# Issuing the value stores and their placements from GpSimd's queue in a vision-transformer block

## The chip, the cores and the metric

The kernel runs on one core of a Trainium2 chip. The metric is the device time of one execution in microseconds (us). The core has a matrix engine (PE in the profile, with its weight loads as PEld), a vector engine (DVE), a scalar engine (ACT), GpSimd (POOL) and SyncE (SP), which here only issues DMAs. Each engine works through its own queue of instructions in order; engines wait for each other by semaphores.

## The reference

128 images of 3 x 64 x 64 pixels pass through a patch embedding, one attention block of 12 heads and one feed-forward block. Every image gives 16 patch tokens and one class token of width 192.

```python
w = einsum('po,eco->ecp', pinv, proj_weight)            # fold the resize into the patch weights
h = einsum('bcipjq,ecpq->bije', patches(x), w) + proj_bias
h = concatenate([cls_tok, h], axis=1)                   # 17 tokens per image
qkv = layernorm(h) @ w_qkv + b_qkv                      # 12 heads of 16
ctx = softmax(q @ k.T / sqrt(16)) @ v
h = h + ctx @ w_out + b_out
h = h + gelu(layernorm(h) @ in_weight.T + in_bias) @ out_weight
```

## The kernel before

The images go in 8 groups of 16 (`G = 8`, `GB = 16`), so 256 patch tokens and two tiles of 128 tokens per group. The order of each engine's work is written out by hand. In round `i` the engines attend over group `i` (two steps, `s0` and `s1`, of 8 images each), project q, k and v of group `i + 1`, embed group `i + 2` and run the feed-forward block of group `i - 1` and the rest of that of group `i - 2`.

The attention product with the values reads a block-diagonal arrangement `vbd` of the values: a token of the image sits in partition `h*17 + t` for head `h`. The value tile has tokens in its partitions, `v_tok`, so the values are moved through DRAM. `place_v(g)` does that in two parts. First it waits for DVE's value sum (`dve_val`) and issues one store of `v_tok` (128 x 2 x 192, 192 KB) to `v_dram[g]`. Then it waits until that store has landed (`v_stored`) and, from the third group on, until the products of group `g - 2` are done with the buffer (`pe_pv`), and issues 12 placements, one for each head of a half and each half. A placement reads 16 tokens of 16 images, 16 numbers each, and writes them to 16 partitions: 256 runs of 64 bytes, 16 KB. The product `pv(s0)` of group `g` waits until all 12 have landed (`v_in`). `values(g)` on DVE (L875) overwrites the single buffer `v_tok` and so waits for the store of the group before.

SP calls `place_v(0)` after the last weight loads and `place_v(i + 1)` at the end of each turn of its loop, behind the result store of group `i - 2` and the load of the pixels of group `i + 5`.

GpSimd computes the inverse root of the variance for both layer norms (`inverse_root`, L1071, written to `rstd`; "ln1" is ahead of attention, "ln2" ahead of the feed-forward block), adds the output bias to the embedded tokens (`hb_s`, L1087), and in round 0 computes the low parts of two weight matrices (L1091, L1094). In a round it does ln2 of group `i - 1`, then ln1 of group `i + 2`, then `hb_s` of that group. DVE's `normalise` (L825, `xn`) waits for each root, and everything that stands behind it in DVE's queue waits with it.

Of the kernel before, what the change touches and what calls it, by code (L numbers as in the profile page):

```python
# [21 lines left out]
P = 128  # L22
E = 192
EH = E // 2
HEADS, DK = 12, 16
HH = HEADS // 2
B, C, PIX = 128, 3, 256
OLD = 1024
NP, NT = 16, 17
GB = 16  # L30
G = B // GB
# [6 lines left out]
STEPS = GB // SB  # L38
# [11 lines left out]
def vit_tower(nc, xt, wt, pinvt, pbias, cls, wqkv, bqkv, bv, wout, bout, win, bin_, w2, ident, hmask, v_dram, vcls_dram,  # L50
              out_p, out_c):
    with ExitStack() as ctx:
        def sb(name, shape, dt=F32):
            return ctx.enter_context(nc.sbuf_tensor(name, shape, dt))
# [45 lines left out]
        vbd = sb("vbd", [HK, 2, GB, 2, EH])  # L100
# [15 lines left out]
        v_tok = spare[:, 0:2 * E].rearrange("p (t e) -> p t e", t=TILES)  # L116
# [45 lines left out]
        v_in = [sem("v_in0"), sem("v_in1")]  # L162
        v_stored, vcls_stored, vcls_in = map(sem, ("v_stored", "vcls_stored", "vcls_in"))
# [37 lines left out]
        @block.sync  # L201
        def _(sp):
            def load_x(g):
                if g >= XSLOTS:
                    sp.wait_ge(pe_embed, TILES * (g - XSLOTS + 1))
                sp.dma_start(x_s[:, g % XSLOTS], xt[g]).then_inc(x_in[g % XSLOTS], 16)

            for k in range(OC):
                sp.dma_start(wt_s[:, k], wt[:, k]).then_inc(w_in[k], 16)
                sp.dma_start(pinv_s[:, k], pinvt[:, k]).then_inc(w_in[k], 16)  # L210
            for r, src in enumerate((cls, pbias, bout, bv)):
                sp.dma_start(spread[:, r, :], src.partition_broadcast(P)).then_inc(spread_in, 16)
            load_x(0)
            sp.dma_start(wqkv_raw[:], wqkv).then_inc(wqkv_in, 16)
            load_x(1)
            load_x(2)

            def place_v(g):
                sp.wait_ge(dve_val, g + 1)
                sp.dma_start(v_dram[g].rearrange("(t p) e -> p t e", p=P), v_tok).then_inc(v_stored, 16)  # L220
                if g >= 2:
                    sp.wait_ge(pe_pv, STEPS * (g - 1))
                sp.wait_ge(v_stored, 16 * (g + 1))
                for h in range(HH):
                    for hf in range(2):
                        at = hf * EH + h * DK
                        sp.dma_start(vbd[h * NT:h * NT + NP, g % 2, :, hf, h * DK:(h + 1) * DK],
                                     v_dram[g].rearrange("(b t) e -> t b e", t=NP)[:, :, at:at + DK]
                                     ).then_inc(v_in[g % 2], 16)

            sp.wait_ge(pe_fold, 4)
            sp.dma_start(win_raw, win).then_inc(win_in, 16)
            load_x(3)
            load_x(4)

            sp.wait_ge(dve_cls_val, 1)
            sp.dma_start(vcls_dram, vcls[:]).then_inc(vcls_stored, 16)
            sp.wait_ge(pool_zero, 1)
            sp.wait_ge(vcls_stored, 16)
            for h in range(HH):  # L240

                sp.dma_start(vbd[h * NT + NP:h * NT + NT, :, :, :, h * DK:(h + 1) * DK].rearrange(
                    "p r b f d -> p (r b f) d"), vcls_dram.rearrange(
                        "i (f d) -> (i f) d", f=2)[:, h * DK:(h + 1) * DK].unsqueeze(0)).then_inc(vcls_in, 16)
            sp.wait_ge(act_w, 1)
            sp.wait_ge(dve_w, 1)
            for dst, src in ((wout_s[:], wout), (bin_s[:], bin_), (w2_raw, w2)):
                sp.dma_start(dst, src).then_inc(late_in, 16)
            place_v(0)
            for i in range(G + 2):  # L250
                if i >= 2:
                    sp.wait_ge(dve_out, TILES * (i - 1))
                    sp.dma_start(out_p[i - 2], os_[:, i % 2]).then_inc(out_done[i % 2], 16)
                if i + 5 < G:
                    load_x(i + 5)
                if i + 1 < G:
                    place_v(i + 1)
            sp.wait_ge(dve_out, TILES * G + 1)
            sp.dma_start(out_c, osc[:]).then_inc(out_done[2], 16)
            sp.wait_ge(out_done[0], 16 * (G // 2))  # L260
            sp.wait_ge(out_done[1], 16 * (G // 2))
            sp.wait_ge(out_done[2], 16)
# [805 lines left out]
        def _(pool):  # L1068
            def inverse_root(ln, n, what, at=0):
                pool.wait_ge(dve_ve, nth[what])  # L1070
                pool.tensor_tensor(rstd[:, ln, at:at + n], ve[:, ln, at:at + n], mhalf[:, 0:n],  # L1071
                                   ALU.pow).then_inc(pool_rstd, 1)

            pool.memset(vbd[:].rearrange("p r b f e -> p (r b f e)"), 0.0).then_inc(pool_zero, 1)
            pool.wait_ge(dve_init, 2)
            inverse_root(0, 1, ("cls", 0))
# [2 lines left out]
            for i in ITER:  # L1079
# [9 lines left out]
                if i == 0:  # L1089
                    pool.wait_ge(act_w, 2)  # L1090
                    pool.tensor_tensor(win_lo[:], win_raw[:, 0:2], win_hi[:, 0:2].bitcast(F32),  # L1091
                                       ALU.subtract).then_inc(pool_w, 1)
                    pool.wait_ge(act_w, 3)
                    pool.tensor_tensor(w2_s[:, :, 1], w2_raw, w2_s[:, :, 0].bitcast(F32),  # L1094
                                       ALU.subtract).then_inc(pool_w, 1)


# [43 lines left out]
```

## Time and profile before

| | |
|---|---|
| median of 3 runs | 227.96 us (227.78 to 228.13) |
| the profiled execution: its own time | 226.42 us |
| the profiled execution: span of its instructions | 224.6 us |
| PE busy | 211.1 us, 94% of the span |
| DVE busy | 152.6 us, 68% |
| ACT busy | 118.0 us, 53% |
| POOL busy | 32.5 us, 14%, 34 instructions |
| value stores issued by SP | 8, 192 KB each, median 3.0 us from issue to landing |
| placements issued by SP | 96, 16 KB each, median 2.0 us from issue to landing |

The profile is of one execution. The span runs from its first to its last instruction; the execution's own time is 1.8 us longer. "Idle before" behind a row is the time in which the engine did nothing just ahead of that instruction, with what ended it. SP's instructions are DMA issues and are shown as SPq; they are not counted as busy time, and the time beside such a row is that of issuing, not of moving the data.

### The profile page before, as it was taken

To read this page: it belongs to the slowest core of one execution; us is meant where nothing else is said; L and a number is where in the kernel's file an instruction comes from. 1 tells how busy PE (TensorE), PEld (TensorE's weight loads), DVE (VectorE), ACT (ScalarE), POOL (GpSimd) and SP (SyncE) were. 2 spreads that over 40 slices of the span, in tenths; PEclk is the share of its full clock that TensorE was granted. 3 is DMA by queue.
4 is the path that set the end of the run, shared out by engine and by line. 5 is a ranking of instruction groups with operands and counts; after the bars stand their busy time and mean duration, and the time that the engine had idled before them with its cause. 6 is when DMAs were issued, how large, how long until landed. Compare 5 with 4: busy or idle time off the path is not lost. (4 is left out here: it accounts for less than half of the span.)

```text
span 224.6 us, 5724 instructions
## 1 busy us (share of the span) xinstructions
PE 211.1 (94%) x2301; PEld 192.3 (86%) x2301; DVE 152.6 (68%) x379; ACT 118.0 (53%) x252; POOL 32.5 (14%) x34
## 2 busy tenths in 40 slices
PE   7999999775999999999999999999999999799994
PEld 3776999764888899999999999999999988689894
DVE  1004575898679877877787778777877777766634
ACT  2000417642065961696169616961696497276670
POOL 9001022291012001200120012001200100101000
PEclk9999999996799999999999999999999999999999
DMA  6999971627250131521230023002300122010001
GB/s 170 353 170 357 392 263 62 171 27 186 28 152 1 42 32 38 166 32 19 75 33 0 3 76 32 1 3 80 29 3 0 38 51 22 0 38 3 3 35 53
DMA packets 35226, 18.20 MB, mean 81 GB/s; under 512 B 27776, under 2 KB 32768, under 8 KB 35072
## 3 DMA queue, kind: packets, MB, share of 16 engines
q1 hardware_dynamic: 34832, 17.77, 30.6%
q8 instruction: 18, 0.29, 0.6%
q10 hardware_dynamic: 368, 0.07, 0.2%
q14 instruction: 8, 0.07, 0.1%
HBM read 14.56 MB, written 3.27 MB: 79 GB/s over the span
## 5 line engine op out<-in xcount | busy, mean ns | idle before, releaser
L1071 POOL TENSOR_TENSOR rstd<-ve,mhalf 128x2 f32<-128x2 f32 (+1 forms) x18 | 12.6, 702 | 175.0 <-DVE ve L819 175.0
L267 PE MATMUL d<-wf,x_s 128*128 128x192 f32 x168 | 30.8, 335 | 0.6 <-DVE wf L888 0.6
L665 ACT ACTIVATE xs<-xn 128x384 fp32r<-128x384 f32 (+1 forms) x18 | 9.1, 505 | 42.3 <-DVE xn L825 42.3
L923 DVE TENSOR_TENSOR gl_lo<-pinv_s,gl_hi 128x512 fp32r<-128x512 f32 (+1 forms) x26 | 17.7, 682 | 17.6 <-ACT gl_hi L681 17.6
L267 PEld LDWEIGHTS d<-wf,x_s 128*128 128x128 f32 x168 | 27.5, 193 | 2.1 <-issue 1.1
L267 PE MATMUL d<-xT,win_hi 128*128 128x256 f32 x138 | 26.2, 286 | 0.1
L267 PE MATMUL d<-w_s,gl_hi 128*128 128x384 f32 x90 | 21.5, 354 | 0.1
L267 PEld LDWEIGHTS d<-xT,win_hi 128*128 128x128 f32 x138 | 20.1, 188 | 1.3 <-ACT xT L661 0.3
L866 DVE TENSOR_SCALAR kbd<-kT,mask_s 96x544 f32<-96x544 f32 x48 | 20.4, 491 | 1.1 <-ACT kT L639 1.1
L267 PE MATMUL d<-xT,wqkv_hi 128*96 128x256 f32 (+1 forms) x90 | 19.3, 294 | 1.0 <-ACT xT L661 1.0
L677 ACT ACTIVATE pinv_s<-d,bin_s 128x256 f32<-128x256 f32 x46 | 19.1, 465 | 1.1 <-PE d L267 1.0
L622 ACT ACTIVATE pexp<-ssub 128x408 f32<-128x408 f32 x16 | 8.7, 544 | 20.1 <-DVE ssub L840 20.0
L267 PE MATMUL d<-xT,win_lo 128*128 128x256 f32 x92 | 18.2, 279 | 0.0
L267 PE MATMUL a_ps<-vbd,pT 102*32 102x96 f32 x480 | 13.7, 257 | 4.8 <-issue 3.8
L267 PEld LDWEIGHTS a_ps<-vbd,pT 102*32 102x32 f32 x480 | 10.3, 113 | 7.8 <-issue 5.2
L681 ACT ACTIVATE gl_hi<-pinv_s 128x512 fp32r<-128x512 f32 (+1 forms) x26 | 16.2, 624 | 0.8
L267 PEld LDWEIGHTS d<-w_s,gl_hi 128*128 128x128 f32 x90 | 15.2, 189 | 1.4 <-ACT gl_hi L681 0.6
L825 DVE TENSOR_SCALAR xn<-h_s,mv,rstd 128x192 f32<-128x192 f32 x16 | 14.4, 937 | 2.0 <-POOL rstd L1071 1.7
L626 ACT ACTIVATE pT<-a_ps 102x512 f32<-102x512 f32 x15 | 9.0, 597 | 12.6 <-PE a_ps L340 12.6
L267 PE MATMUL s_ps<-kbd,qT 96*32 96x102 f32 x512 | 15.1, 255 | 0.2 <-DVE kbd L866 0.2
L267 PEld LDWEIGHTS d<-xT,win_lo 128*128 128x128 f32 x92 | 14.1, 188 | 0.0
L267 PEld LDWEIGHTS s_ps<-kbd,qT 96*32 96x32 f32 x512 | 12.0, 109 | 1.9 <-issue 1.5
(138 smaller groups left out, 436.3 us busy)
## 6 DMA issues: line engine op xcount, KB each, us to landing
x_s<-xt SPq DMA_DIRECT2D x8, 768.0 KB, 5.9
wt_s<-wt SPq DMA_DIRECT2D x8, 288.0 KB, 5.1
v_dram<-wt_s SPq DMA_DIRECT2D x8, 192.0 KB, 3.0
vbd<-v_dram SPq DMA_DIRECT2D x96, 16.0 KB, 2.0
out_p<-wt_s SPq DMA_DIRECT2D x8, 192.0 KB, 1.9
wt_s<-win SPq DMA_DIRECT2D x1, 1152.0 KB, 9.8
pinv_s<-pinvt SPq DMA_DIRECT2D x8, 128.0 KB, 5.2
wqkv_raw<-wqkv SPq DMA_DIRECT2D x1, 864.0 KB, 12.6
```

The source lines that it names most:

```text
L267: return pe.matmul(out, lhsT, rhs, start=start, stop=stop)
L622: act.activation(pexp[:], ssub[:], ACT.Exp, scale=SCALE).then_inc(act_exp, 1)
L626: act.activation(pT[:, s % 2].rearrange("p a b q -> p (a b q)"), attn_bank(s)[0:HK, :], ACT.Copy).then_inc(act_pt, 1)
L665: return act.activation(xs[:, at:at + n, 0, :], xn[:, at:at + n, :], ACT.Copy)
L677: last = act.activation(raw[:, m * w:(m + 1) * w], src[:, m * w:(m + 1) * w], ACT.Gelu, bias=bin_s[:, c:c + 1])
L681: act.activation(gl[0][:, chunks[0]:chunks[0] + k, cols], raw[:, 0:k * w].rearrange("p (c n) -> p c n", c=k), ACT.Copy).then_inc(act_gh, 1)
L825: ins = dve.tensor_scalar(dst[:, t, :], src(t), mv[:, ln, t, 0:1], rstd[:, ln, t:t + 1], ALU.subtract, ALU.mult)
L866: ins = dve.tensor_scalar(kbd[:, :, :, h * NT:(h + 1) * NT].rearrange("p a b t -> p (a b) t"), kT[:].rearrange("p a (b t) -> p (a b) t", t ...
L923: dve.tensor_tensor(gl[1][:, at, cols], gl_raw[:, n % 2, 0:k * w].rearrange("p (c n) -> p c n", c=k), gl[0][:, at, cols].bitcast(F32), ALU ...
L1071: pool.tensor_tensor(rstd[:, ln, at:at + n], ve[:, ln, at:at + n], mhalf[:, 0:n], ALU.pow).then_inc(pool_rstd, 1)
```

## The change

`place_v` moves from SP's program to GpSimd's. Its waits, its store and its 12 placements stay word for word the same but for the issuing engine.

```diff
@@ SP
-            def place_v(g):
-                sp.wait_ge(dve_val, g + 1)
-                sp.dma_start(v_dram[g].rearrange("(t p) e -> p t e", p=P), v_tok).then_inc(v_stored, 16)
-                ...
@@
                 sp.dma_start(dst, src).then_inc(late_in, 16)
-            place_v(0)
             for i in range(G + 2):
@@
                     load_x(i + 5)
-                if i + 1 < G:
-                    place_v(i + 1)
@@ GpSimd
+            def place_v(g):
+                pool.wait_ge(dve_val, g + 1)
+                pool.dma_start(v_dram[g].rearrange("(t p) e -> p t e", p=P), v_tok).then_inc(v_stored, 16)
+                if g >= 2:
+                    pool.wait_ge(pe_pv, STEPS * (g - 1))
+                pool.wait_ge(v_stored, 16 * (g + 1))
+                for h in range(HH):
+                    for hf in range(2):
+                        at = hf * EH + h * DK
+                        pool.dma_start(vbd[h * NT:h * NT + NP, g % 2, :, hf, h * DK:(h + 1) * DK],
+                                     v_dram[g].rearrange("(b t) e -> t b e", t=NP)[:, :, at:at + DK]
+                                     ).then_inc(v_in[g % 2], 16)
@@ GpSimd's loop over i, at its end
+                if -1 <= i < G - 1:
+                    place_v(i + 1)
```

The first place is GpSimd's queue at the start, from the root of ln1 of group 1 on. Before it reads:

```order
L1071 TENSOR_TENSOR rstd<-ve,mhalf 128x2 [waits dve_ve]
L1087 TENSOR_TENSOR hb_s<-h_s,spread 128x384
L1071 TENSOR_TENSOR rstd<-ve,mhalf 128x2 [waits dve_ve]
L1087 TENSOR_TENSOR hb_s<-h_s,spread 128x384
L1091 TENSOR_TENSOR win_lo<-wt_s,win_hi 128x1536 [waits act_w]
L1094 TENSOR_TENSOR w_s<-wqkv_raw,w_s 128x6x192 [waits act_w]
```

With the change the same stretch of GpSimd's queue reads:

```order
L1055 TENSOR_TENSOR rstd<-ve,mhalf 128x2 [waits dve_ve]
L1084 TENSOR_TENSOR hb_s<-h_s,spread 128x384
L1060 DMA v_dram<-wt_s 128x2x192 [waits dve_val]
L1067 DMA vbd<-v_dram 16x16x16 [waits v_stored]
L1067 DMA vbd<-v_dram 16x16x16 x11
L1055 TENSOR_TENSOR rstd<-ve,mhalf 128x2 [waits dve_ve]
L1084 TENSOR_TENSOR hb_s<-h_s,spread 128x384
L1088 TENSOR_TENSOR win_lo<-wt_s,win_hi 128x1536 [waits act_w]
L1091 TENSOR_TENSOR w_s<-wqkv_raw,w_s 128x6x192 [waits act_w]
L1060 DMA v_dram<-wt_s 128x2x192 [waits dve_val]
L1067 DMA vbd<-v_dram 16x16x16 [waits v_stored]
```

The store of group 0 (`v_dram<-wt_s`), the wait for its landing and its 12 placements now stand between the root of group 1 and that of group 2, and those of group 1 stand behind both weight parts.

The second place is GpSimd's queue in a middle round. Before (an "x2" is the root of ln2 followed by that of ln1):

```order
L1071 TENSOR_TENSOR rstd<-ve,mhalf 128x2 [waits dve_ve] x2
L1087 TENSOR_TENSOR hb_s<-h_s,spread 128x384
L1071 TENSOR_TENSOR rstd<-ve,mhalf 128x2 [waits dve_ve] x2
L1087 TENSOR_TENSOR hb_s<-h_s,spread 128x384
L1071 TENSOR_TENSOR rstd<-ve,mhalf 128x2 [waits dve_ve] x2
```

And with the change:

```order
L1055 TENSOR_TENSOR rstd<-ve,mhalf 128x2 [waits dve_ve] x2
L1084 TENSOR_TENSOR hb_s<-h_s,spread 128x384
L1060 DMA v_dram<-wt_s 128x2x192 [waits dve_val]
L1067 DMA vbd<-v_dram 16x16x16 [waits v_stored,pe_pv]
L1067 DMA vbd<-v_dram 16x16x16 x11
L1055 TENSOR_TENSOR rstd<-ve,mhalf 128x2 [waits dve_ve] x2
L1084 TENSOR_TENSOR hb_s<-h_s,spread 128x384
```

Between `hb_s` of one round and the root of ln2 of the next there now stand 13 DMA issues and the wait for the store. SP keeps the pixel loads, the result stores and the weight loads, in their order, with nothing between them.

## Rows read from the trace of the kernel before

**Rows 1.** The page, busy time of the engines: us, share of the span, instructions.

```profile
PE 211.1 (94%) x2301; PEld 192.3 (86%) x2301; DVE 152.6 (68%) x379; ACT 118.0 (53%) x252; POOL 32.5 (14%) x34
```

**Rows 2.** One middle round by engine, from ln2's root to the next one.

```profile
core 0: us, PE busy (x) PEld busy (x) DVE busy (x) ACT busy (x) POOL busy (x), PEclk, DMA share, GB/s
108.19:130.58 22.39, 22.39 (x274) 21.13 (x273) 17.45 (x45) 13.85 (x29) 2.37 (x4) 1.00 0.16 28
```

**Rows 3.** Timeline of GpSimd in that round: start, duration, line, what.

```profile
108.19 0.70 POOL L1071 TENSOR_TENSOR rstd<-ve,mhalf 128x2 f32<-128x2 f32 x1 [13.67 <-DVE ve L819]
...
115.88 1.02 POOL L1087 TENSOR_TENSOR hb_s<-h_s,spread 128x384 f32<-128x384 f32 x1
```

**Rows 4.** Timeline of SP's queue: stores and placements of two groups.

```profile
40.98 0.43 SPq L220 DMA_DIRECT2D v_dram<-wt_s  x1
45.33 5.79 SPq L227 DMA_DIRECT2D vbd<-v_dram  x12
...
108.61 0.38 SPq L220 DMA_DIRECT2D v_dram<-wt_s  x1
110.67 5.72 SPq L227 DMA_DIRECT2D vbd<-v_dram  x12
```

**Rows 5.** The placements' line, L227: issue to landing.

```profile
DMA to landing us min/median/max: 1.7/2.0/3.2
```

**Rows 6.** Timeline of PE: the first product with the values.

```profile
52.86 1.51 PE L267 MATMUL a_ps<-vbd,pT 102*32 102x96 f32 x32 [3.76 <-issue]
```

**Rows 7.** GpSimd's instructions by shape: total us, mean ns of one, idle before.

```profile
L1087 POOL TENSOR_TENSOR hb_s<-h_s,spread 128x384 f32<-128x384 f32 x8 | 8.1, 1010 | 0.0
...
L1078 POOL TENSOR_TENSOR hbcls<-spread 128x192 f32<-128x192 f32 x1 | 0.6, 589 | 0.0
```

**Rows 8.** Timeline of DVE: a value sum, and a normalisation beside GpSimd's weight parts.

```profile
37.93 0.56 DVE L875 TENSOR_TENSOR wt_s<-d,spread 128x384 f32<-128x384 f32 x1 [0.51 <-PE d L267]
...
45.88 5.40 DVE L825 TENSOR_SCALAR xn<-h_s,mv,rstd 128x192 f32<-128x192 f32 x2
```

**Rows 9.** Timeline of GpSimd in rounds 0 to 2.

```profile
43.40 0.70 POOL L1071 TENSOR_TENSOR rstd<-ve,mhalf 128x2 f32<-128x2 f32 x1 [7.86 <-DVE ve L819]
...
45.03 3.47 POOL L1091 TENSOR_TENSOR win_lo<-wt_s,win_hi 128x1536 fp32r<-128x1536 f32 x1
48.56 2.61 POOL L1094 TENSOR_TENSOR w_s<-wqkv_raw,w_s 128x1152 fp32r<-128x1152 f32 x1
65.65 0.70 POOL L1071 TENSOR_TENSOR rstd<-ve,mhalf 128x2 f32<-128x2 f32 x1 [14.48 <-DVE ve L819]
70.45 0.69 POOL L1071 TENSOR_TENSOR rstd<-ve,mhalf 128x2 f32<-128x2 f32 x1 [4.10 <-DVE ve L819]
...
85.83 0.70 POOL L1071 TENSOR_TENSOR rstd<-ve,mhalf 128x2 f32<-128x2 f32 x1 [13.71 <-DVE ve L819]
```

**Rows 10.** Timeline of PE in the middle round: values' product, embedding.

```profile
109.71 0.87 PE L267 MATMUL a_ps<-vbd,pT 102*32 102x96 f32 x32
...
111.26 2.22 PE L267 MATMUL d<-wf,x_s 128*128 128x192 f32 x12
```

**Rows 11.** Timeline of DVE in the middle round.

```profile
109.00 0.67 DVE L825 TENSOR_SCALAR xn<-h,mv,rstd 128x192 f32<-128x192 f32 x2 [0.42 <-POOL rstd L1071]
...
113.51 0.36 DVE L901 TENSOR_TENSOR h_s<-d,spread 128x192 f32<-128x192 f32 x1 [0.74 <-PE d L267]
...
116.03 1.28 DVE L825 TENSOR_SCALAR xn<-h_s,mv,rstd 128x192 f32<-128x192 f32 x2
117.22 2.55 DVE L866 TENSOR_SCALAR kbd<-kT,mask_s 96x544 f32<-96x544 f32 x6
```

**Rows 12.** Timeline of DVE: the value sum of the last group.

```profile
178.97 0.55 DVE L875 TENSOR_TENSOR wt_s<-d,spread 128x384 f32<-128x384 f32 x1
```

**Rows 13.** Timeline of GpSimd there.

```profile
175.32 0.70 POOL L1071 TENSOR_TENSOR rstd<-ve,mhalf 128x2 f32<-128x2 f32 x1 [13.67 <-DVE ve L819]
192.72 0.69 POOL L1071 TENSOR_TENSOR rstd<-ve,mhalf 128x2 f32<-128x2 f32 x1 [16.71 <-DVE ve L819]
```

More of the change, by code:

```diff
@@ L216, in _ @@
             load_x(2)
-            def place_v(g):
-                sp.wait_ge(dve_val, g + 1)
-                sp.dma_start(v_dram[g].rearrange("(t p) e -> p t e", p=P), v_tok).then_inc(v_stored, 16)
[L221 to L229, printed above, removed]
             sp.wait_ge(pe_fold, 4)
```

## The prediction

> **What bounds the kernel now.** I read the page's busy times first. PE works for 211.1 of 224.6 us, GpSimd for 32.5 in 34 instructions [rows 1]. A middle round, cut from one root of ln2 to the next, shows PE busy for all of its 22.39 us, at full clock, and GpSimd for 2.37 [rows 2]. So the round is PE's, and an engine that is not PE may grow until its own round is longer than 22.4 us. The reader should then look at GpSimd's timeline: its last work of a round ends at 116.90 (115.88 + 1.02), and after 13.67 us of idleness, as before the 108.19 row, the next root comes [rows 3]. That idle time is the room that the change fills.
>
> SP's queue shows what is put there. In the middle round the store is issued at 108.61 (0.38) and the 12 placements run from 110.67 for 5.72 us, 0.48 each [rows 4]; the last lands 2.0 us after its issue [rows 5], about 118.4, while the product that needs it is a round after 109.71 [rows 10], at 132.1. No time is lost on values there. At the start there is: the store goes out at 40.98 though the value sum ended at 38.49 (37.93 + 0.56) [rows 4, 8], its placements end at 51.12, and PE stands idle for 3.76 us before the first product at 52.86 [rows 6]. That is all a quicker placement could win.
>
> **The change, part by part.** SP loses 104 issues, 13 for each of 8 groups. Its remaining loads and stores can only start earlier; no middle round has PE waiting for one, so I count 0. GpSimd gets the 104 issues and eight waits for a store to land. What matters is x, the time for which one issue holds GpSimd's queue, since roots stand behind it. The trace has no DMA issued by GpSimd.
>
> The bounds of x: from below, SP's 0.48 us. From above I take GpSimd's element rate: `win_lo` handles 1536 elements in 3.47 us, 2.26 ns each [rows 9]. A placement has 256 runs to list on the reading and as many on the writing side; with two steps for each of these 512 items it would be 1024 x 2.26 ns = 2.3 us. In between, 192 elements take 0.589 us and 384 take 1.010 [rows 7], so 2.19 ns each on a fixed 0.17: 256 items (both sides in parallel) give 0.73, 512 (one after the other) 1.29. The nearest row in size is `hb_s` with its 384 elements and 1.01 us. I take x = 1.1, a little above it for the strided addresses. It is an estimate, and the forecast hangs on it.
>
> The Trainium skill (DMA: Bandwidth & Descriptors, Latency and other measured facts) gives about 1 us to the first byte for a DMA issued from GpSimd, against about 600 ns from SP. An estimate of x = 1.0 from that page would put the sum below 10.4 us lower, at 252. The trace does not show GpSimd's side; SP's 0.48 us of issuing fits in the other figure.
>
> *Start, group 0.* GpSimd is idle from 35.5 on (7.86 us before the 43.40 row) [rows 9], so the store starts at 38.6 and is issued by 39.7. From the end of SP's issue (41.41) to the first placement (45.33) went 3.9 us, beside weight loads; in the middle 1.7 (108.99 to 110.67) [rows 4]. I take 2.8 between them: 42.5. Twelve placements end at 55.7. The root of group 2 was at 43.40 [rows 9]: 12.3 late, though DVE had its normalisation only at 51.28 (45.88 + 5.40) [rows 8]. The product of group 0 starts at 57.7 in place of 52.86.
>
> *Group 1.* Behind that root come `hb_s`, `win_lo` and `w_s`: 0.7 + 1.0 + 3.5 + 2.6 = 7.8 [rows 3, 9], to 63.5. Store 1.1, landing 1.7, placements 13.2: 79.5. The root of ln2 of group 0 was at 65.65 [rows 9], so it is 13.9 late. DVE and PE, some 5 to 9 us late themselves, are ready before it.
>
> *Group 2.* The root of ln1 came 4.8 us after that of ln2 (70.45 less 65.65). PE's next product now waits for the placement's landing, 2.0 more: 86.3. Root and `hb_s` 1.7, then 1.1 + 1.7 + 13.2: 104.0, against 85.83 [rows 9]. 18.2 late.
>
> *Middle rounds.* With the root of ln2 at t, the last placement lands at t + 2.0 and the product of the round starts then. The embedding starts 1.55 us behind the product's start and lasts 2.22 [rows 10]: t + 5.8. From its end (113.48) to the end of `hb_s` (116.90), over the sum at 113.51 and the statistics, are 3.4 us [rows 3, 11]: t + 9.2. Then 13x + 1.7. The loop through GpSimd is 10.9 + 13x: 25.2 us at x = 1.1, against PE's 22.4. It decides from x = 0.88 on. Four rounds (85.83 to 175.32) [rows 9, 13] add 4 x 2.8 = 11.2: 29.4 late.
>
> *Last group.* The value sum ends 4.2 us after the root (178.97 + 0.55 less 175.32) [rows 12, 13], some 2.0 later behind the late product. 6.2 + 1.1 + 1.7 + 13.2 = 22.2 to the next root, against 17.4: 4.8 more. Behind it GpSimd has no DMA, and the end keeps its length. Sum: 34.2 us.
>
> So the span is 258.8 and the profiled execution 260.6. That of before took 226.42 with a span of 224.6, and the median of the runs shown, 227.96, is 1.5 above it: 262. One tenth of a us in x moves this by 10.4 (104 issues).
>
> **The rivals.**
> - *Cheap issues: PE's round hides all but the start.* At x = 0.73 group 0's root comes at 50.9, group 1's follow-up at 69.9 (4.3 late), group 2's 3.8 late; the loop is 20.4, under 22.4, and the last group adds nothing: 4 us more, 232. The 13.67 us of idle time speak for it; against it that SP needs 0.48 with nothing but issuing to do and GpSimd 0.59 for 192 simple elements.
> - *No slower: GpSimd is as quick as SP's queue.* The mechanism is the start's idle 3.76 us. At x = 0.48 the placements end at 47.7 and land at 49.6, 3.3 before 52.86; DVE's normalisation, which stood beside `win_lo` for 5.40 us, would end near 49.7 in place of 51.28, so about 1.5 is kept: 226.5. It decides for x under about 0.6. No GpSimd row speaks for it.
> - *Dear issues.* With x = 1.5 the same sum gives 34.2 + 41.6 = 75.8 more, 304; with 2.3 some 387. For it: two lists of 256 strided runs; against it, the rate of 2.19 ns per element would have to be passed by more than half.
> - *DVE and GpSimd stand in each other's way.* Two normalising instructions take 0.67 us with GpSimd idle, 1.28 beside `hb_s` [rows 11] and 5.40 beside `win_lo` and `w_s` [rows 8]. The six mask products, 2.55 us at 117.22 [rows 11], would now run beside the store's issue, which starts at 116.9. If the issue waits for them, each group pays up to 2.55: 8 x 2.55 = 20 more, 282. If they wait for it, PE pays little, since a group's masks are needed only a few us later. The Trainium skill says (SBUF — State Buffer, the box on the "DVE blocks DMA" trap) that descriptors of a GpSimd DMA can't be written while DVE runs in one of its two-port modes; by that rule it is the issue that waits, and the 282 follows. The 5.40 us agree that the two block each other, and no run here shows it for a DMA.
>
> **How the numbers follow.** Forecast (x from 0.9 to 1.4, 241 to 293 by the slope) 0.55; blocking by DVE 0.11; dear issues 0.18, half of it above 308; cheap issues 0.10; no slower 0.06. The range is 238 to 308: below it lie the no-slower case and part of the cheap one, above it the dearest, together about 2 in 10. About 0.2% can be told from no change by a measurement of this kernel; the no-slower case splits in 0.03 faster and 0.03 same, the rest is slower, 0.94.
>
> **What would show it.** GpSimd's timeline must show 13 DMA issues between `hb_s` and the next root of ln2, and the mean of one placement is x. The idle time before the roots of ln2 must be nearly gone, and the roots of ln2 from the second group on must lie about 25 us apart; 22.4 would mean that PE still hides it all. The waits must have DVE's `xn` waiting for GpSimd's `rstd` for some us in every round, and PE idle in the middle rounds. The root of group 2 should come near 56 and that of ln2 of group 0 near 80. If DVE blocks the issues, the store's issue beside the masks is the long one. Wrong would be: roots at their old distance, or a placement under 0.88 us.

## The result: 2.1% slower, where 262 us was forecast

The median of four runs is 232.49 us (231.59 to 232.86). The kernel before, run beside it, has 227.87 (226.33 to 228.13). The ratio is 1.0211, with a 95% interval of 1.0157 to 1.0266: some 3.6 to 6.1 us more. The sign was forecast, the size was not: 262 is far off, and 232.49 lies below the range of 238 to 308. It is the time of the rival with cheap issues, 232, but that rival's way to it was not the one taken, as shown below. Every ratio here and below leaves out executions over 1.5% above the fastest of the same kernel as slow ones; only `before_weights_late` has any, five of its ten.

The profiled execution took 232.86 us with a span of 231.1, so 6.5 more than the span of before. That is more than the 4.6 between the medians, since the two profiled executions themselves are 6.4 apart (232.86 and 226.42).

The page of the kernel after: busy times, the DMA queues (packets, MB, share of 16 engines' span), and the placements (count, KB each, us to landing).

```profile
PE 211.9 (92%) x2301; PEld 193.0 (84%) x2301; DVE 155.2 (67%) x379; ACT 118.0 (51%) x252; POOL 92.8 (40%) x138
...
q1 hardware_dynamic: 6544, 14.62, 19.0%
q0 software_dynamic: 3584, 3.15, 7.2%
...
vbd<-v_dram POOLq DMA_DIRECT2D x96, 16.0 KB, 2.1
```

GpSimd went from 34 instructions to 138 and from 32.5 to 92.8 us [rows 1]: that is 104 issues and 60.3 us, 0.58 each. The landing of a placement, 2.1 us, is nearly what it was on SP's queue [rows 5].

The timeline of GpSimd after, from the first store on (start, duration, line, what, idle time before it):

```profile
39.10 0.99 POOL L1060 DMA_DIRECT2D v_dram<-wt_s  x1 [3.73 <-DVE wt_s L859]
42.33 6.70 POOL L1067 DMA_DIRECT2D vbd<-v_dram  x12 [2.23 <-DMA v_dram<-wt_s]
49.04 0.72 POOL L1055 TENSOR_TENSOR rstd<-ve,mhalf 128x2 f32<-128x2 f32 x1
49.74 0.98 POOL L1084 TENSOR_TENSOR hb_s<-h_s,spread 128x384 f32<-128x384 f32 x1
50.69 3.42 POOL L1088 TENSOR_TENSOR win_lo<-wt_s,win_hi 128x1536 fp32r<-128x1536 f32 x1
54.08 2.60 POOL L1091 TENSOR_TENSOR w_s<-wqkv_raw,w_s 128x1152 fp32r<-128x1152 f32 x1
...
59.34 7.46 POOL L1067 DMA_DIRECT2D vbd<-v_dram  x12 [1.96 <-DMA v_dram<-wt_s]
71.97 0.71 POOL L1055 TENSOR_TENSOR rstd<-ve,mhalf 128x2 f32<-128x2 f32 x1 [5.17 <-DVE ve L803]
...
92.17 0.71 POOL L1055 TENSOR_TENSOR rstd<-ve,mhalf 128x2 f32<-128x2 f32 x1 [1.94 <-DVE ve L803]
...
100.81 0.75 POOL L1060 DMA_DIRECT2D v_dram<-wt_s  x1
105.84 6.69 POOL L1067 DMA_DIRECT2D vbd<-v_dram  x12 [4.28 <-DMA v_dram<-wt_s]
114.55 0.71 POOL L1055 TENSOR_TENSOR rstd<-ve,mhalf 128x2 f32<-128x2 f32 x1 [2.01 <-DVE ve L803]
...
199.15 0.72 POOL L1055 TENSOR_TENSOR rstd<-ve,mhalf 128x2 f32<-128x2 f32 x1 [3.26 <-DVE ve L803]
```

Twelve placements take 6.70 us, 0.56 each. The roots of ln2 at 71.97, 92.17, 114.55 and 199.15 answer to those of before at 65.65, 85.83, 108.19 and 192.72 [rows 3, 9, 13]. They are 6.3, 6.3, 6.4 and 6.4 us late. So nothing is lost in the six rounds between the first and the last of these, and all of it before 71.97. The root of ln2 still waits for DVE, 2.01 us in place of 13.67 in the middle round: GpSimd's work, issues and waits for landings together take nine tenths of PE's round, and no more. The same round by engine (us, then busy time and instructions of PE, PEld, DVE, ACT, POOL, then the granted clock, DMA share, GB/s):

```profile
92.17:114.55 22.38, 22.38 (x274) 21.15 (x273) 17.55 (x45) 13.84 (x29) 9.77 (x17) 1.00 0.24 64
```

It is as long as before and all PE's [rows 2]. DVE's work in it grew by 0.1 us only.

The loss is made in the stretch from 49 to 67 us. DVE after:

```profile
49.87 7.22 DVE L809 TENSOR_SCALAR xn<-h_s,mv,rstd 128x192 f32<-128x192 f32 x2 [4.62 <-POOL rstd L1055]
...
58.38 0.58 DVE L824 TENSOR_TENSOR ssub<-s_ps,smax 128x408 f32<-128x408 f32 x1
```

The two `xn` instructions apart (shortest, middle and longest duration in ns):

```profile
L809 DVE TENSOR_SCALAR xn<-h_s,mv,rstd x2: 366/3648/6930, 49.9 to 56.7; 128x192 f32<-128x192 f32 x2
```

PE after:

```profile
50.82 0.87 PE L251 MATMUL a_ps<-vbd,pT 102*32 102x96 f32 x32 [1.53 <-issue]
59.59 1.09 PE L324 MATMUL v<-id_s,pexp 128*102 128x128 f32 x4 [7.91 <-ACT pexp L606]
...
62.91 3.73 PE L251 MATMUL d<-wf,x_s 128*128 128x192 f32 x12
66.57 0.94 PE L251 MATMUL s_ps<-kbd,qT 96*32 96x102 f32 x32
```

And PE before, the same work:

```profile
54.30 1.10 PE L340 MATMUL v<-id_s,pexp 128*102 128x128 f32 x4
...
57.62 2.71 PE L267 MATMUL d<-wf,x_s 128*128 128x192 f32 x12
60.26 0.94 PE L267 MATMUL s_ps<-kbd,qT 96*32 96x102 f32 x32
```

The reader should follow it in this order. The first product with the values runs 2.0 us earlier than before (50.82 against 52.86 [rows 6]). The 12 placements themselves take longer than on SP, 6.70 us against 5.79, but start 3.0 earlier: the store leaves 1.9 earlier (39.10 against 40.98 [rows 4]), since it no longer stands behind the weight loads, and lands 2.2 us after its issue has ended in place of 3.9. But the root of group 2 is 5.6 late, at 49.04. DVE's normalisation starts at 49.87, 0.13 behind GpSimd's `hb_s`, and its two instructions end at 57.09, just after `w_s` (56.68). The first of them alone takes 6.93 us, the second 0.37. Before, the pair ended at 51.28 [rows 8]: 5.8 earlier. Behind it in DVE's queue stands the maximum and the difference `ssub` of step 1's softmax. PE has nothing else in order, waits 7.91 us, and goes on at 59.59, 5.3 late. Its clock has fallen meanwhile (stretches of 4 us, same columns as above):

```profile
54.00:58.00 4.00, 0.00 (x0) 0.00 (x0) 3.96 (x5) 0.00 (x0) 3.39 (x3) 0.50 0.02 8
58.00:62.00 4.00, 2.41 (x24) 2.02 (x28) 3.97 (x10) 1.98 (x5) 2.66 (x4) 0.50 0.20 53
62.00:66.00 4.00, 4.00 (x37) 3.72 (x27) 1.88 (x5) 0.03 (x1) 4.00 (x8) 0.50 0.19 28
66.00:70.00 4.00, 3.88 (x54) 3.36 (x53) 1.85 (x4) 1.75 (x5) 0.81 (x2) 1.00 0.63 188
```

From 54 to 66 the granted clock is 0.50, the 1.2 GHz level, and full again from 66 on. In the kernel before, where PE had idled for 3.76 us, it was 0.50 too from 54 to 58, but 0.92 from 58 to 62, so most of the embedding ran at full clock. The twelve products of the embedding take 3.73 us in place of 2.71, 1.0 more. 5.3 + 1.0 = 6.3 at `s_ps` (66.57 against 60.26), and that is the distance kept to the end.

### The profile page after: what moved, and what is told of

It reads as the page before. It is cut to its first block and busy times, and to the rows that moved or that the text cites. A ratio compares the mean times of both kernels' runs of the same rounds, so it can differ in the third digit from the quotient of the medians.

```text
span 231.1 us, 5724 instructions
## 1 busy us (share of the span) xinstructions
PE 211.9 (92%) x2301; PEld 193.0 (84%) x2301; DVE 155.2 (67%) x379; ACT 118.0 (51%) x252; POOL 92.8 (40%) x138
## 3 DMA queue, kind: packets, MB, share of 16 engines
q1 hardware_dynamic: 6544, 14.62, 19.0%
q0 software_dynamic: 3584, 3.15, 7.2%
## 5 line engine op out<-in xcount | busy, mean ns | idle before, releaser
L1067 POOL DMA_DIRECT2D vbd<-v_dram x96 | 54.3, 574 | 21.9 <-DMA v_dram<-wt_s 21.4
L251 PE MATMUL d<-wf,x_s 128*128 128x192 f32 x168 | 31.8, 343 | 0.6 <-DVE wf L872 0.6
L251 PEld LDWEIGHTS d<-wf,x_s 128*128 128x128 f32 x168 | 28.5, 199 | 2.1 <-issue 1.1
L251 PE MATMUL d<-xT,win_hi 128*128 128x256 f32 x138 | 26.2, 286 | 0.1
L850 DVE TENSOR_SCALAR kbd<-kT,mask_s 96x544 f32<-96x544 f32 x48 | 20.9, 500 | 0.7 <-ACT kT L623 0.7
L809 DVE TENSOR_SCALAR xn<-h_s,mv,rstd 128x192 f32<-128x192 f32 x16 | 16.2, 1052 | 6.7 <-POOL rstd L1055 6.3
L251 PE MATMUL d<-xT,win_lo 128*128 128x256 f32 x92 | 18.2, 279 | 0.0
L251 PE MATMUL a_ps<-vbd,pT 102*32 102x96 f32 x480 | 13.0, 249 | 2.6 <-issue 1.5
L251 PE MATMUL s_ps<-kbd,qT 96*32 96x102 f32 x512 | 15.1, 255 | 0.1
L251 PEld LDWEIGHTS a_ps<-vbd,pT 102*32 102x32 f32 x480 | 9.8, 109 | 5.5 <-issue 3.0
```

The source lines that it names most:

```text
L251: return pe.matmul(out, lhsT, rhs, start=start, stop=stop)
L809: ins = dve.tensor_scalar(dst[:, t, :], src(t), mv[:, ln, t, 0:1], rstd[:, ln, t:t + 1], ALU.subtract, ALU.mult)
L850: ins = dve.tensor_scalar(kbd[:, :, :, h * NT:(h + 1) * NT].rearrange("p a b t -> p (a b) t"), kT[:].rearrange("p a (b t) -> p (a b) t", t ...
L1067: pool.dma_start(vbd[h * NT:h * NT + NP, g % 2, :, hf, h * DK:(h + 1) * DK], v_dram[g].rearrange("(b t) e -> t b e", t=NP)[:, :, at:at + D ...
```

## The experiments

The theory after this trace: the whole loss is group 0's, because its 13 issues push the root of group 2 into the moment at which GpSimd has `hb_s`, `win_lo` and `w_s` in one row, and DVE's `xn` is shut out until the row ends. The rivals: the issues also cost something in the other seven groups; or the late root costs by itself, whatever GpSimd does behind it; or issues hold other engines up. Where the expectations use letters, A and A1 are the collision, A2 the late root by itself, B a cost in every group, and C a cost that the kernel before had already.

**Group 0 apart from the rest.** `g0_sp` leaves group 0's store and placements on SP and gives the other seven groups to GpSimd. `g0_pool` is the reverse. Both count group 0 on semaphores of its own.

```diff
 g0_sp:   SP:     + place_v(0)                  GpSimd: - if -1 <= i < G - 1:
                                                        + if 0 <= i < G - 1:
 g0_pool: SP:     + if i + 1 < G: place_v(i+1)  GpSimd: - if -1 <= i < G - 1: place_v(i + 1)
                  (from i = 0 on)                       + if i == -1: place_v(0)
```

> Group 0's store and 12 placements stay on SP; GpSimd issues those of groups 1 to 7. Theory A (the whole loss sits at the start: the root of group 2 waits behind 13 issues and a landing, and the normalisation behind it then runs into GpSimd's two weight parts): the root of group 2 is back at about 43.4 us, the normalisation ends near 51.3, the root of ln2 of group 0 near 65.7, the median within 0.5 us of the kernel before, although 7 of 8 groups are issued by GpSimd. Rival B (GpSimd's issues or its software queue cost something in every round): seven eighths of the 4.6 us remain, about 232.

> Group 0 alone is issued by GpSimd, groups 1 to 7 by SP as before. Theory A: the whole loss, 4.0 to 5.0 us over the kernel before, root of group 2 near 49. Rival B: about an eighth of it, 0.6 us.

Measured: `g0_sp` 227.45 us against 226.99, ratio 1.0033 (1.0009 to 1.0058). `g0_pool` 232.13, ratio 1.0241 (1.0181 to 1.0300). Seven groups on GpSimd cost 0.3% (0.1 to 0.6%, 0.2 to 1.3 us); group 0 alone costs all that the change costs. DVE's normalisation in `g0_pool`:

```profile
50.58 7.21 DVE L827 TENSOR_SCALAR xn<-h_s,mv,rstd 128x192 f32<-128x192 f32 x2 [4.96 <-POOL rstd L1075]
```

It is the 7.22 of the changed kernel again. In `g0_sp` GpSimd's timeline and DVE's show something more:

```profile
44.95 3.47 POOL L1107 TENSOR_TENSOR win_lo<-wt_s,win_hi 128x1536 fp32r<-128x1536 f32 x1
48.80 2.62 POOL L1110 TENSOR_TENSOR w_s<-wqkv_raw,w_s 128x1152 fp32r<-128x1152 f32 x1 [0.39 <-ACT w_s L737]
```

```profile
46.70 2.13 DVE L826 TENSOR_SCALAR xn<-h_s,mv,rstd 128x192 f32<-128x192 f32 x2
```

Here GpSimd happened to wait 0.39 us between its two parts, and DVE got in: the pair ends at 48.83, not behind `w_s`. Before, with a step of only 0.06 between them, it lasted 5.40, to the end of `w_s` [rows 8, 9]: its two instructions took 2.74 each, the first until 0.12 behind `win_lo`, the second until 0.12 behind `w_s`.

**The weight parts moved away.** `weights_late` puts both behind the placements of group 1.

```diff
                     pool.tensor_tensor(hb_s[...], ...)
+                if -1 <= i < G - 1:
+                    place_v(i + 1)
                 if i == 0:
                     ... win_lo, w_s ...
-                if -1 <= i < G - 1:
-                    place_v(i + 1)
```

> As the changed kernel, but GpSimd computes the two weight parts behind the placements of group 1 instead of ahead of its store. The root of group 2 stays late (49.0). Theory A1 (the lateness alone costs little; the 7.22 us in which the normalisation stands beside the weight parts cost the rest): two normalising instructions take 1.3 us or less and end near 51.2, PE's idle 7.9 us shrinks to about 2, and the median is 226 to 228. Rival A2 (the late root itself costs): the normalisation still takes long or the median stays at 231 to 232.5.

Measured: 229.81 us, ratio 1.0112 (1.0043 to 1.0181). The intervals of this ratio and of the changed kernel's overlap, from 1.0157 to 1.0181; the traces are clearer. DVE:

```profile
49.40 1.27 DVE L809 TENSOR_SCALAR xn<-h_s,mv,rstd 128x192 f32<-128x192 f32 x2 [4.21 <-POOL rstd L1055]
...
63.93 2.56 DVE L803 TENSOR_SCALAR ve<-mv 128x2 f32<-128x2 f32 x1
```

The collision is gone: 1.27 us, as in any round beside `hb_s` [rows 11]. Another has come: `ve`, two numbers wide and 0.17 us long elsewhere, starts 0.1 behind `w_s` (63.83 to 66.46) and ends with it. PE waits 2.48 us for what stands behind it, and its clock is 0.70 from 66 to 70 and 0.50 from 70 to 74. The root of ln2 follows at 66.58. GpSimd itself was busy with `w_s` until 66.46, so the root could not have come sooner with `ve` on time either: this run does not tell the hold on `ve` from GpSimd's own full queue. The expectation held for `xn` (1.3 us) and for PE's idle time there (1.99 us in place of 7.91), and missed the time, 226 to 228.

**Weight parts late in the kernel before.** `before_weights_late` keeps SP's issues and lets the weight parts wait until DVE's count of finished key masks, `dve_k`, is 2.

```diff
+                    pool.wait_ge(dve_k, 2)
                     pool.tensor_tensor(... win_lo ...)
```

> The kernel before, with GpSimd's two weight parts made to wait for the mask products of group 1, so that the normalisation of group 2 stands beside nothing but the bias addition. Theory A: normalisation 1.3 us in place of 5.40, but the median does not move (within 0.5 us), since PE waits at 52.86 for the landing of group 0's placements, not for DVE. Rival C (the 5.40 us were on the path before already): 2 to 4 us faster.

Measured: ratio 1.0017 (0.9978 to 1.0056) over five executions, no change; over all ten the median is 229.35. That is thin, and nothing below rests on it: `before_cx`, the same control with a later wait, follows.

**More issues for the same bytes.** `halves` splits each placement by images into two of 128 runs (24 issues for a group), `quarters` into four of 64 runs (48).

```diff
+                        for b0 in range(0, GB, GB // 2):      # quarters: GB // 4
-                            pool.dma_start(vbd[..., g % 2, :, ...], v_dram[g]...[:, :, at:at + DK])
+                            pool.dma_start(vbd[..., g % 2, b0:b0 + GB // 2, ...],
+                                           v_dram[g]...[:, b0:b0 + GB // 2, at:at + DK])
```

> As the changed kernel, but each placement is issued as two of 8 images (128 runs each), 24 issues a group. It tells what an issue's 0.564 us consists of. Fixed cost F (0.56 each whatever the runs): 13.4 us of placements a group; the root of group 2 comes near 56 in place of 49.0, and a middle round through GpSimd is 9.2 + 0.75 + 2.5 + 13.4 = 25.9 us against PE's 22.4, so 7 + 4 x 3.5 and some more for the last group: about 255. Cost per run R (0.28 each): nothing moves, 232.5. Half and half: near 0.43, 10.3 us a group, hidden in the middle rounds, 3.6 us at the start: 236.

> As the changed kernel, but each placement is issued as four of 4 images (64 runs each), 48 issues a group. Meant to push GpSimd past PE, to test the recorded loop (fixed part about 12 us with the measured store and landing, then the issues). With 0.56 each: 27 us of issues, rounds of 39, about 370. With half of the cost fixed (0.35 each): 17 us, rounds of 29, 232.5 + 10 + 5 x 6.8 = 277. With the cost wholly per run: 232.5. The distance between the roots of ln2 in the middle rounds should be 12.4 us plus the issues' time, within 1 us, wherever that is over 22.4.

Measured: `halves` 273.04 us, ratio 1.2027 (1.1911 to 1.2144); `quarters` 368.9, ratio 1.6255 (1.6144 to 1.6366). GpSimd in `halves`, one round:

```profile
120.08 12.52 POOL L1068 DMA_DIRECT2D vbd<-v_dram  x24 [4.09 <-DMA v_dram<-wt_s]
132.62 0.72 POOL L1055 TENSOR_TENSOR rstd<-ve,mhalf 128x2 f32<-128x2 f32 x1
```

And in `quarters`:

```profile
154.09 24.17 POOL L1068 DMA_DIRECT2D vbd<-v_dram  x48 [3.45 <-DMA v_dram<-wt_s]
178.28 0.72 POOL L1055 TENSOR_TENSOR rstd<-ve,mhalf 128x2 f32<-128x2 f32 x1
```

One issue takes 0.558 us with 256 runs (6.70 / 12), 0.522 with 128 (12.52 / 24) and 0.504 with 64 (24.17 / 48): some 0.49 fixed and 0.3 ns for a run. The Trainium skill (DMA: Bandwidth & Descriptors, Anatomy of one DMA — SWDGE (gpsimd) path) says that building descriptors is a small part of a DMA's fixed cost and that many can be built before it shows. The three numbers agree with the second half: four times the runs add a tenth to the issue. In both kernels the root now follows the last issue at once, and the rounds are GpSimd's: 104.98 to 132.62 is 27.6 us, 139.70 to 178.28 is 38.6. Against the issues' own time that leaves 15.1 and 14.4 us for the rest of the loop, and 13.3 to 15.4 over the four middle rounds of each kernel. The expectation for `quarters` had its time (about 370) and came out some 2 us a round short; that for `halves` had about 255 for a cost per issue, 18 us too little. The prediction's loop had 10.9 us and the store's issue, 11.7, for this rest; 1.8 to 2.4 us of the difference are in the wait for the store to land, 3.45 and 4.09 us here where 1.7 was taken. In both of these rounds the last load of pixels was issued 3.3 us ahead of the store; in the other middle rounds the wait was 2.2 to 3.1. From `halves` to `quarters` the time grows by 95.9 us, and the issues by 8 x 11.65 = 93.2: past the threshold each us of issuing is a us of the kernel's time.

**The root ahead of the store.** `root_first` takes the root of group 2 before the store of group 0, so that `xn` meets no collision.

```diff
                 inverse_root(...)                 # ln1 of group i + 2
+                if i == 0:
+                    place_v(0)
                 pool.tensor_tensor(hb_s[...], ...)
-                if -1 <= i < G - 1:
+                if 0 <= i < G - 1:
```

> As the changed kernel, but for group 0 GpSimd does the root of group 2 first and then the store and the placements; the bias addition and the weight parts follow. If the late root were the cause by itself (A2), the loss goes: about 228. By the theory of collisions: the normalisation ends near 48.5, but the first product waits for placements issued 5 us later (near 56 in place of 50.8), and the mask products of group 1 then stand beside the weight parts (over 4 us in place of 2.6), so 230 to 232.5.

Measured: 234.72, ratio 1.0338 (1.0267 to 1.0409), slower than the change itself and than expected. DVE:

```profile
48.25 0.56 DVE L859 TENSOR_TENSOR wt_s<-d,spread 128x384 f32<-128x384 f32 x1 [3.98 <-DMA v_dram<-wt_s]
48.73 0.67 DVE L809 TENSOR_SCALAR xn<-h_s,mv,rstd 128x192 f32<-128x192 f32 x2
...
58.85 5.85 DVE L850 TENSOR_SCALAR kbd<-kT,mask_s 96x544 f32<-96x544 f32 x6
```

`xn`, beside the first of the placements' issues (48.46 on), takes 0.67 us, the time with GpSimd idle: these issues did not shut it out. But the store now leaves 4.8 late and holds up the next value sum (48.25), the product waits 5.72 us until 56.80, the masks, 2.55 us elsewhere [rows 11], take 5.85 beside the weight parts, and at 73.14 PE has waited 2.32 us for the placements of group 1. One collision went, and others came.

**One weight part in a landing's gap.** `gap` runs `w_s` while the store of group 1 lands and `win_lo` behind its placements. `split_late` takes the gap of group 2's store instead.

```diff
             def place_v(g):
                 ... store ...
+                if g == 1:                        # split_late: g == 2
+                    pool.wait_ge(act_w, 3)
+                    ... w_s ...
 PE, gap alone:
-                    pe.wait_ge(pool_w, 1)
+                    pe.wait_ge(pool_w, 2)             # win_lo is now the second to be done
```

> As the changed kernel, but the second weight part runs while GpSimd waits for group 1's store to land, and the first one behind group 1's placements. DVE has nothing of its own SBUF-to-SBUF work in the former time. Collision theory: normalisation 1.3 us, the statistics' last step blocked for at most 1 us in place of 2.4, PE idles less than 1 us at a time from 54 to 75 us and keeps its full clock from 66 to 74 (where moving both parts behind the placements showed 0.50 to 0.70): 226 to 227.5, level with the kernel before or a little under it. If the clock does not depend on that idle time, it stays at 229 to 230.

> All groups from GpSimd, as in the changed kernel; the first weight part behind group 1's placements, the second one in the time in which GpSimd waits for group 2's store to land. The root of ln2 of group 0 is then free at 64.2 (in the kernel that moved both parts it waited until 66.6). The second part stands beside the last mask product and a difference of the hidden layer of round 1, up to 1 us: 226 to 228.5, near the kernel before, with the middle rounds at 22.4 us.

Measured: `gap` 231.89, ratio 1.0224 (1.0162 to 1.0286), no better than the change; `split_late` 229.89, ratio 1.0129 (1.0088 to 1.0170). GpSimd in `gap`:

```profile
51.11 0.75 POOL L1060 DMA_DIRECT2D v_dram<-wt_s  x1
51.88 2.63 POOL L1065 TENSOR_TENSOR w_s<-wqkv_raw,w_s 128x1152 fp32r<-128x1152 f32 x1
...
61.97 3.46 POOL L1094 TENSOR_TENSOR win_lo<-wt_s,win_hi 128x1536 fp32r<-128x1536 f32 x1
```

DVE in `gap`:

```profile
50.31 4.62 DVE L809 TENSOR_SCALAR xn<-h_s,mv,rstd 128x192 f32<-128x192 f32 x2 [4.93 <-POOL rstd L1055]
...
60.76 5.10 DVE L815 TENSOR_TENSOR xs<-xn,xs 128x384 fp32r<-128x384 f32 x1
```

`xn` began beside `hb_s` and was let in only when `w_s` ended (54.51), although a DMA issue stood between the two. `xs` started 1.21 us ahead of `win_lo`, beside two placement issues, had not ended when `win_lo` began though it takes 0.49 in `weights_late`, and ended 0.4 behind it, at 65.86. What held it in those first 1.21 us stays open. In `split_late` the root of ln2 of group 0 came at 65.05, 0.6 ahead of before, and the masks then met `w_s` (72.33 for 5.38 us). The 1 us that I had expected for that was 2.8, and PE stood idle for 2.69 behind it.

**A wait for the normalisation.** `xn_wait` is the changed kernel with `win_lo` held back until `xn` is done.

```diff
+                    pool.wait_ge(dve_xn, 3)
                     pool.tensor_tensor(... win_lo ...)
```

> As the changed kernel, but GpSimd's first weight part waits until DVE has normalised group 2, a wait of about 1 us that does nothing else. Theory (in the changed kernel the first of the two normalising instructions starts beside the bias addition and is not let in until GpSimd's unbroken row of bias addition and both weight parts is done, 6.93 us): with the row broken it ends with the bias addition, 0.98 us after its start, and both take 1.3 us. The weight parts then run from about 51.5 to 57.5 and hold up the mask products of group 1 (over 4 us in place of 2.6), so the median gains only part: 229 to 231.5. Rival (the instruction is slow for another reason, as traffic of the placements): it stays near 7 us.

Measured: 230.7, ratio 1.0166 (1.0118 to 1.0214), within the expected time. `xn` takes 1.27 us, and the masks behind it are shut out by the weight parts:

```profile
54.04 5.96 DVE L850 TENSOR_SCALAR kbd<-kT,mask_s 96x544 f32<-96x544 f32 x6
```

But the masks are not what the time that is left goes into: PE works without a pause from 54.03 to 66.18, straight through them. It then waits for the placements of group 1. GpSimd's root of ln2 and PE's product:

```profile
67.18 0.72 POOL L1055 TENSOR_TENSOR rstd<-ve,mhalf 128x2 f32<-128x2 f32 x1
68.87 0.87 PE L251 MATMUL a_ps<-vbd,pT 102*32 102x96 f32 x32 [2.69 <-DMA vbd<-v_dram]
```

The root follows the last placement at once, 1.5 late, and the product comes 3.4 late (65.44 before); the clock is 0.57 from 70 to 74, and the next root of ln2 is 4.2 late (90.06 against 85.83). So the expected time came out for another reason than the one expected, by luck. And group 0's lateness has two ways to PE. One is DVE's, through `xn`. The other is GpSimd's own queue: group 1's store and placements stand behind the late root and both weight parts. In the changed kernel DVE's is the longer and hides GpSimd's, so keeping `xn` out of the row gives back little: 1.0166 against the change's 1.0211, with intervals that overlap.

**The weight parts in a stretch where DVE has room.** In `g0_pool_cx` group 0 is GpSimd's, the rest SP's as in `g0_pool`, so that GpSimd's own queue has no further group in it, and the weight parts wait until DVE has written the context of both steps of group 0 (`dve_cx`), behind the masks. `before_cx` is the control, the kernel before with that wait alone.

```diff
+                    pool.wait_ge(dve_cx, 2)
                     pool.tensor_tensor(... win_lo ...)
```

> The kernel before, with both weight parts made to wait for the second context product of round 0, after which DVE has no work that reads both operands from SBUF until 64 us. Control for the next kernel: the normalisation takes 0.7 us in place of 5.40, but the first product still waits for placements issued by SP until 52.9, so the median stays within 0.4 us of the kernel before.

> Group 0's store and placements from GpSimd, groups 1 to 7 from SP, and the weight parts wait as in the control. The root of group 2 stays late (49.0 to 49.8). If a late root costs nothing once the collision is gone, the first product starts near 51 in place of 52.9, the root of ln2 of group 0 comes at 64.2 to 65.2 in place of 65.7 and PE keeps full clock from 66 us on: 225.5 to 227, 0 to 1.5 us under the kernel before. If the lateness has a cost of its own, 228 to 230.

Measured: `before_cx` ratio 1.0012 (0.9985 to 1.0039), `g0_pool_cx` 226.61 us, ratio 0.9988 (0.9956 to 1.0019). GpSimd in the control:

```profile
66.02 0.70 POOL L1071 TENSOR_TENSOR rstd<-ve,mhalf 128x2 f32<-128x2 f32 x1 [0.30 <-DVE ve L819]
```

GpSimd in `g0_pool_cx`:

```profile
49.37 0.72 POOL L1075 TENSOR_TENSOR rstd<-ve,mhalf 128x2 f32<-128x2 f32 x1
...
66.17 0.70 POOL L1075 TENSOR_TENSOR rstd<-ve,mhalf 128x2 f32<-128x2 f32 x1 [1.83 <-DVE ve L821]
```

DVE and PE in it:

```profile
50.20 1.26 DVE L827 TENSOR_SCALAR xn<-h_s,mv,rstd 128x192 f32<-128x192 f32 x2 [4.54 <-POOL rstd L1075]
...
51.52 0.87 PE L267 MATMUL a_ps<-vbd,pT 102*32 102x96 f32 x32 [1.81 <-issue]
53.97 1.09 PE L340 MATMUL v<-id_s,pexp 128*102 128x128 f32 x4 [1.58 <-ACT pexp L624]
```

This pair settles what group 0 costs. The root of group 2 is as late as in the changed kernel (49.37; in the control 43.13), and the root of ln2 comes at 66.17 against 66.02 in the control: once nothing shuts DVE out, a late root costs no more than the earlier product gains. Between `g0_pool` and `g0_pool_cx` only that one wait differs, and it is worth 2.5% (1.0241 against 0.9988, intervals far apart). The product is 1.8 us earlier than in the control (53.28), yet that gain isn't seen at the end: the late `ssub` leaves PE idle for 1.58 in its place, and the embedding's products run at a lower clock than in the control (0.74 from 58 to 62 against 0.88; both 0.50 from 54 to 58). With all eight groups on GpSimd none of the places tried for the weight parts was free: the best of those kernels, `weights_late` and `split_late`, stayed at 1.0112 and 1.0129. No version beat the kernel before by more than its interval.

## Why the prediction was wrong, step by step

The steps that failed are x, taken at 1.1 us and measured at 0.56, and the start, which had no term for DVE's `xn` meeting GpSimd's weight parts (6.93 us in one instruction). The sign came out right by luck: the slow-down that was forecast for the middle rounds did not happen, and the one that did was not forecast.

- **What bounds the kernel, and where GpSimd has room: right.** PE's round stayed 22.38 us, and the 13.67 us of idle time took the issues.
- **x, one issue on GpSimd's queue: wrong, and the forecast hung on it.** 1.1 was taken, 0.56 is measured (0.75 for a store, 0.99 for the first). Both bounds held it, 0.48 and 2.3; the choice between them was the fault. `hb_s` is near in elements but an issue is not work by elements: its time hardly depends on how many runs it lists. The nearest row in kind was SP's issue, 0.48.
- **Middle rounds: wrong by that step.** The threshold of x = 0.88 was not reached. By its own formula the loop is 10.9 + 13 x 0.56 = 18.2 us, under PE's 22.4, and the 11.2 us for four rounds and the 4.8 of the last group fell away. The fixed part of the loop was itself 1.6 to 3.7 us too small (13.3 to 15.4 in the split kernels, against its 10.9 and 0.75 for the store), so the threshold was too high: the roots of ln2 at 92.17 and 114.55 had only 1.94 and 2.01 us to spare, 0.16 for each of 12 placements, and I now estimate that it decides from about 0.7 (13.3 to 15.4 us of 22.4 leave 0.58 to 0.76 for each). The formula's slope was right: in `halves` and `quarters`, past the threshold, time grows one for one with the issues.
- **Start, group 0: right in its beginning, wrong in its follow-up.** The first placement was put at 42.5 and came at 42.33. With x = 0.56 the same line gives the root at 49.2, and 49.04 is seen. But the step ended at the root. It did not ask what `xn`, now 5.6 us late, would meet on GpSimd.
- **Group 1: wrong in who comes last.** The step held that DVE and PE are ready before GpSimd. GpSimd was free at 66.8 (59.34 + 7.46) and then waited 5.17 us for DVE. With the measured x, this step would have put the root of ln2 about 0.8 us late (49.2 + 7.8 + 0.76 + 1.96 + 6.7 = 66.4 against 65.65), and the 2.0 us that the next product waits for the landing, from the group 2 step, would have put PE's product at 68.4, 3.0 late. `xn_wait` shows this path with `xn` out of the way: 67.18 and 68.87. So the right x alone would have given about 229 by the roots and 231 by the product, and the trace has 6.3 late. Two errors of opposite sign stood in the sum: some 33 of its 34.2 us came from x, and the collision had no term.
- **Cheap issues, 232:** its time came out and its cause did not. Its 4 us were issues in front of the ln2 root at x = 0.73. That way is there, as `xn_wait` shows, but in the changed kernel `xn`'s comes in later and hides it.
- **No slower, decided for x under 0.6:** x was there, and the product came earlier, by 2.0 us where this rival had its placements land 3.3 earlier. Its sentence that the normalisation "would end near 49.7" is the one that fell: it ended at 57.09.
- **DVE and GpSimd in each other's way:** the right pair of engines, the wrong place. It put the cost on the store's issue beside the masks. There the issue takes 0.75 in every round, as it does away from them (0.74 at 186.24), and DVE's busy time grew 0.1 us in a round. A placement's issue is held up by a mask, but only where the two meet, in group 1: three of its 12 take 0.80 to 0.83 in place of 0.56, and the row 7.46 in place of 6.70. All 96 (shortest, middle and longest in ns):

```profile
L1067 POOL DMA_DIRECT2D vbd<-v_dram x96: 564/564/834, 42.3 to 195.3; - x96
```

  The rule that the prediction took from the Trainium skill (SBUF — State Buffer, the "DVE blocks DMA" trap), by which the issue waits for DVE, does not show in the store's row and shows in these three, at 0.8 us once and not at 2.55 in each group. It cost nothing here, as GpSimd then waited 5.17 us for DVE. What blocks for long is GpSimd's arithmetic on SBUF. The row that says so was in the prediction, 5.40 us beside `win_lo` and `w_s` [rows 8], used as a sign for a DMA and not as the price of moving `xn` to the start of that row.

The Trainium skill (SBUF — State Buffer, Who interferes with whom) says that DVE in a two-port mode, which a `tensor_scalar` such as `xn` can enter, and GpSimd share a pair of ports as an exclusive lock: whoever issues first has it for its whole instruction, and the other blocks fully. The trace agrees with the order (`xn` starts 0.13 us behind `hb_s` and is the one that waits). In length it agrees in the kernel before, where the first `xn` got in 0.12 us behind the end of `win_lo`, and differs in the kernel after, 6.93 us over three instructions; the measurement decides.

## What to carry to other kernels

Before DMA issues move to the queue of an engine that computes, count issues times the measured hold (here 0.56 us) plus the landing of what they wait for, and set it against the idle time ahead of the next instruction that others wait for; where it fitted here, in the middle rounds, nothing was lost, and the whole loss was where the order of arrivals changed. At each such place, look at what a delayed DVE instruction will stand beside: one of 0.3 us that started just behind a row of long GpSimd instructions took the whole row, 6.93 us. Look also at what stands behind the late work in the same queue, as it may be the next to come last (`xn_wait`). So put such GpSimd work behind a wait on a point after which DVE has no SBUF-to-SBUF work of the kinds listed below for its length, and try the same wait in the unchanged kernel as a control.

## What the runs showed of the hardware

- **The shut-out can last a row, and not only an instruction.** It lasted 6.93 us over `hb_s`, `win_lo` and `w_s` with no step between them, and 4.3 of the 4.62 us in `gap` across a DMA issue. It ended between two back-to-back parts in the kernel before (2.74 us, with a step of 0.06) and in `xn_wait`, where the first mask took 1.29 us and ended 0.3 behind `win_lo`, with `w_s` already started. What decides between the two is not shown. A wait of 0.39 us in GpSimd's queue let DVE in (`g0_sp`), and so did a store's issue behind which GpSimd waits for the landing: `xn` then takes 1.27 (`weights_late`) to 1.28 us. Why the issue in `gap`, with `w_s` 0.02 us behind it, did not let DVE in was not tried and stays open.
- **Short instructions suffer as much as long ones:** `ve`, 0.17 us elsewhere, took 2.56 beside `w_s`.
- **Not every DVE instruction is shut out.** Held were `xn`, `ve` and the masks (`tensor_scalar` from SBUF to SBUF) and `xs` (two operands in SBUF). Beside `win_lo` in `xn_wait` the sums, maxima, reciprocals and the instructions with an operand in PSUM kept their usual 0.30 to 0.58 us.
- **An issue from GpSimd is nearly free of what it lists:** 0.504, 0.522 and 0.558 us for 64, 128 and 256 runs. Beside DVE's masks it took up to 0.83.
- **The software queue packs the same data otherwise.** The page of the kernel before has one large queue, with 34832 packets, 17.77 MB and a share of 30.6%. After, 28288 of these packets are gone from it (34832 less 6544), and what they moved, 3.15 MB, is 3584 packets of the software queue. The shares after are 19.0 and 7.2%, 26.2 together, and a placement lands in 2.1 us in place of 2.0.
- **An idle PE can pay twice.** After 7.91 us of waiting the granted clock stood at 0.50 until 66, 1.0 us more on the embedding; after the 2.48 us in `weights_late` it was 0.70 from 66 to 70 and 0.50 from 70 to 74, and the second root of ln2 came 3.5 us late (89.33 against 85.83) where the first was 0.9 late (66.58 against 65.65). Not each wait did it: in `root_first` PE waited 2.32 us until 73.14, and the clock read 1.00 from 70 to 78.
